# Stores of the table's products issued by ScalarE in place of SyncE, in a graph-attention kernel

**Profiler page.** One profiled execution on the slowest core, in us unless ns is written; L12 is line 12 of the kernel. 1 busy time (PEld: TensorE's weight loads), 2 busy tenths in 40 slices (PEclk: granted clock), 3 DMA queues, 4 the chain that ended last, 5 costly groups with the idle time before them and its releaser, 6 DMA issues.

```text
span 4075.3 us, 57811 instructions
## 1 busy us (share of the span) xinstructions
PE 2978.4 (73%) x10450; PEld 1456.9 (36%) x10451; DVE 1424.9 (35%) x3476; ACT 772.1 (19%) x1317; POOL 3064.8 (75%) x3236
## 2 busy tenths in 40 slices
PE   6987767777777777777777777777777777777776
PEld 4543333333333333333333333333333333333333
DVE  5444444444434444444432222222222222222223
ACT  4321111111111111111111111111111111111112
POOL 7777777777777777777777777777777777777776
PEclk8999899889889889898988989888888889888888
DMA  7444444444444444444444333333333333433432
GB/s 216 141 131 118 120 123 118 118 118 119 120 121 118 117 118 121 121 118 117 118 116 109 106 105 105 105 105 105 109 105 105 106 105 109 105 104 105 121 109 75
DMA packets 304783, 471.37 MB, mean 116 GB/s; under 512 B 80513, under 2 KB 146049, under 8 KB 304322
## 3 DMA queue, kind: packets, MB, share of 16 engines
q1 hardware_dynamic: 199794, 256.52, 21.4%
q0 software_dynamic: 103296, 211.76, 19.9%
q10 hardware_dynamic: 1360, 0.20, 0.0%
HBM read 448.32 MB, written 19.86 MB: 115 GB/s over the span
## 4 chain that ended last, share of the span: by engine, by line
POOL 68%; issue 22%; PE 5%; DMA 4%; POOLq 1%; DVE 0%; ACT 0%; SPq 0%; DVEq 0%
POOL rows L499 67%; DMA rows<-pq_dram,src_i 3%; PE banks L728 1%; PE banks L773 1%; DMA xa<-in_x_chunks_dram 1%; PE banks L744 1%; PE banks L782 1%; PE banks L693 1%; POOLq L515 1%; PE banks L759 0%; POOLq L516 0%; PE banks L736 0%; PE banks L753 0%; DMA pq_dram<-hidden 0%; ACT hidden L598 0%
## 5 line engine op out<-in xcount | busy, mean ns | idle before, releaser
L499 POOL DMA_INDIRECT rows<-pq_dram,src_i x3159 | 2991.2, 947 | 967.0 <-issue 948.5
L1019 DVE SCALAR_TENSOR_TENSOR hidden<-banks,bias_col,sloped 128x512 f32<-128x512 f32 x806 | 605.1, 751 | 2328.5 <-ACT sloped L636 1198.1
L744 PE MATMUL banks<-ident,rows 128*128 128x128 f32 x3159 | 549.5, 301 | 1023.9 <-DMA rows<-pq_dram,src_i 1022.7
L636 ACT ACTIVATE sloped<-banks,bias_col 128x512 f32<-128x512 f32 x806 | 553.9, 687 | 3206.8 <-PE banks L744 3139.9
L728 PE MATMUL banks<-hidden,a_wide 128*128 128x512 f32 x1612 | 954.4, 678 | 8.1 <-DVE hidden L1019 7.8
L773 PE MATMUL banks<-edge,w_fold 128*128 128x512 f32 x1612 | 938.3, 667 | 0.0
L744 PEld LDWEIGHTS banks<-ident,rows 128*128 128x128 f32 x3159 | 382.6, 150 | 1339.9 <-DMA rows<-pq_dram,src_i 1283.3
L782 PE MATMUL banks<-onehot,pk 128*128 128x512 bf16 x2418 | 688.6, 395 | 1.4 <-DVE onehot L1001 1.4
L782 PEld LDWEIGHTS banks<-onehot,pk 128*128 x2418 | 251.6, 104 | 650.2 <-issue 565.2
L773 PEld LDWEIGHTS banks<-edge,w_fold 128*128 128x128 f32 x1612 | 322.2, 218 | 263.9 <-issue 263.9
L1001 DVE TENSOR_SCALAR onehot<-dst_b,iota_f 128x512 bf16<-128x512 uint16 x806 | 295.8, 367 | 9.7 <-issue 3.5
(11 more groups left out here) (161 smaller groups left out, 696.7 us busy)
## 6 DMA issues: line engine op xcount, KB each, us to landing
dst_b<-in_dst_pairs_dram SPq DMA_DIRECT2D x403, 256.0 KB
edge<-in_edges_dram SPq DMA_DIRECT2D x403, 256.0 KB
rows<-pq_dram,src_i POOLq DMA_INDIRECT x3159
xa<-in_x_chunks_dram SPq DMA_DIRECT2D x25, 256.0 KB, 4.2
pq_dram<-hidden SPq DMA_DIRECT2D x25, 256.0 KB, 3.5
node_x<-in_x_blocks_dram SPq DMA_DIRECT2D x100, 64.0 KB
node_r<-in_x_rows_dram SPq DMA_DIRECT2D x100, 64.0 KB
y_dram<-node_y SPq DMA_DIRECT2D x100, 64.0 KB
```

The source lines that it names most:

```text
L499: pool.indirect_dma_start(to, None, source, bass.IndirectOffsetOnAxis(at, 0)).then_inc(s, 16)
L636: act.activation(sloped[:, h, 0:n], pre[2 * slot + h][:, 0:n], ACT.Identity, bias=bias_col[:, 1:2], scale=SLOPE).then_inc(s_sloped, 1)
L744: last = pe.matmul(pre[2 * slot + h][:, k * P:(k + 1) * P], rows[:, 2 * u + h, k, :], ident[:, :], is_transpose=True, start=False, stop=(k ...
L1019: dve.scalar_tensor_tensor(out=hidden[:, j, 0:n], in0=pre[j][:, 0:n], scalar=bias_col[:, 0:1], in1=sloped[:, h, 0:n], op0=ALU.add, op1=ALU ...
```

**Starting point.**

| | before |
|---|---|
| time, median of three runs | 4078.42 us (4077.43 to 4080.38) |
| time of the profiled execution | 4077.44 us |
| its span in the profile | 4075.3 us |
| busy: TensorE / VectorE / ScalarE / GpSimd | 73% / 35% / 19% / 75% |
| chain that ended last, by engine | GpSimd 68%, issue 22%, TensorE 5%, DMA 4% |

**Reference program.**

```python
h = x @ Wn + bn
q, k, v = x @ Wq + bq, x @ Wk + bk, x @ Wv + bv
eh = edge_attr_64 @ We + be
attn_in = concat([q[src], k[dst], eh])            # one row per edge
hmid = leaky_relu(attn_in @ A1 + b1, 0.2)
scores = leaky_relu(hmid @ A2 + b2, 0.2)
w = softmax(scores.mean(axis=-1), axis=0)         # over all edges
out = segment_sum(w[:, None] * v[dst], src)
y = layernorm(h + out) * gamma + beta
result = layernorm(x + y)
```

**Modification.** ScalarE issues the store of chunk c-1 behind its copies of round c, and SyncE issues no stores of products any more; behind its last load of a chunk SyncE waits for all copies of products before it goes on to the late weights.

```diff
             def table_step(c):
                 wait(sp, s_table, c - XA + 1)
                 sp.dma_start(xa[:, c % XA, :], x_chunks[c, :, :]).then_inc(s_xa[c % XA], 16)
-                if c >= XA:
-                    products_out(c - XA)
...
-            for c in range(chunks - XA, chunks):
-                products_out(c)
+            sp.wait_ge(s_pq, chunks)
             sp.dma_start(wv_sb[:, :], wv).then_inc(s_late, 16)
...
+            def products_out(c):
+
+                act.wait_ge(s_pq, c + 1)
+                act.dma_start(pq_dram[c * CW:(c + 1) * CW, :].rearrange("(j p) d -> p j d", p=P),
+                              pq_sb[:, c % WIDE, :, :]).then_inc(s_pq_out[c % WIDE], 16)
+
             for c in range(chunks):
                 table_step(c)
+                if c > 0:
+                    products_out(c - 1)
             middle(chunks - 1)
+            products_out(chunks - 1)
```

More of the change, by code:

```diff
@@ L387, in _ @@
             sp.dma_start(a1_in[:, :, :], A1.rearrange("(c p) n -> p c n", p=P)).then_inc(s_first, 16)
[L389 to L393, removed]
             def table_step(c):
```

**Outcome.** Run time stayed within half a per cent, down by 0.12%.

The changed kernel takes 4072.51 us (median of 22 runs, 4068.9 to 4075.16), the kernel before 4077.86 us (median of the 22 runs beside them): a ratio of 0.9988, with a 95% interval from 0.9983 to 0.9994. The span of the profiled execution fell from 4075.3 to 4068.6 us.

A forecast was written before the change was run, and what follows sets the result against it. GpSimd's 3159 product gathers, 1.247 us apiece, were taken to bound the kernel (3940 of 4078 us); an earlier first gather was counted as 4 us: 4078.4 - 4 = 4074.4 us, range 4071.2 to 4078.8.

The forecast's parts named there:

- The mechanism in the table stage: SyncE's queue while the table is built: a load waits behind a product store; alone it could go about 1.5 us earlier.
- The wait given back: TensorE's table steps: of 19.2 us waiting for node chunks, loads with a store ahead should give back some 5 to 10.
- the ceiling: Start of GpSimd's product gathers: an earlier table removes only the wait for TensorE beyond the issue gap, 4.52 - 0.30 = 4.2 us.
- most of it would be lost: Before the product gathers: GpSimd must first issue 64 raw-row gathers, 67.1 us busy and 23.5 idle, so little arrives; 4 us counted.
- a little more: GpSimd's early raw-row gathers: extra gain beyond 4.2 us if they themselves are held up less; no size given.
- The cost on ScalarE: ScalarE's 25 table rounds: each gains a store issue, 0.38 us on SyncE, and the last store goes one copy later.
- The slower case: ScalarE's 25 issues, 9.5 us, delay copies freeing TensorE's banks: first gather about 8 us later, 4086 us; over 0.2% slower: 0.03.

**Why the prediction was right, and where its sizes were off.**

The main cause of the measured gain: GpSimd, which issues 3159 gathers of products one after the other at an unchanged pace (3952.8 us from the first to the last before, 3953.0 after), could start the first one at 89.24 us instead of 95.56. It waits there for TensorE's first group of edges, which was done at 79.57 us instead of 94.69, because the loads of the table stage no longer stood behind a wait for a copy. The median fell by 5.35 us, from 4077.86 to 4072.51, with an interval from 2.4 to 6.9 us. The prediction named this path, said 4074.4 us with a range from 4071.2 to 4078.8 and a change within 0.2%; the measured time lies inside.

- The mechanism in the table stage was right: a load of node chunks stood in SyncE's queue behind a store that waited for a later copy. With the stores put back into SyncE's queue one chunk later TensorE waited 9.3 us for chunks, as in the changed kernel (9.1) and not as before (19.2); with the stores left on ScalarE and only the wait put back into SyncE's queue it waited 17.6 us. So the wait did it, and not a second queue. The Trainium skill, on the page "DMA: Bandwidth & Descriptors", section "Issuing engines are not separate DMA queues", says that the DMAs of all issuing engines run on the same 16 DMA engines, and that issuing from several saves only the time of the issue. The trace agrees in the main: with the stores one chunk later in SyncE's queue, 10.35 of the 14.19 us of the table's lead came without a second issuing engine, and 3.0 of the other 3.8 lie in TensorE's multiplications, at a lower granted clock.
- The wait given back was sized about right, the table's lead too small. The prediction said that 5 to 10 us of TensorE's waiting for chunks would come back; the wait fell by 10.1 us (19.2 to 9.1), and by 8.0 (16.3 to 8.3) in a second execution of each table stage (the two kernels with spare products behind the table). But the table was done 14.2 us sooner, and 12.1 in the second pair. The rest, about 4 us, for which the prediction had no term, is mostly TensorE's own busy time: its 200 multiplications took 49.7 us instead of 53.5 (50.5 instead of 54.7 in the second pair). In the first pair the granted clock was 0.76 and 0.72 between 40 and 60 us before, where TensorE waited 2 to 4 us at a time for chunks, and 1.00 after. This error did not touch the time, as the forecast rests on the ceiling below.
- That most of it would be lost was right, and for the reason given: the 64 early gathers, which GpSimd issues meanwhile, end at 88.9 us, so that 6.3 of 14.2 us arrive. TensorE's first group is done at 79.57 us, and where TensorE sets the start the gather follows it by 0.87 us (94.69 to 95.56 in the kernel before), so TensorE is ready 8.8 us too early. Shown by delay, with eight spare products on TensorE between the table and the edges: in the changed kernel its first group came 7.4 us later and the first product gather 0.56 us; in the kernel before 3.3 us later and the gather 3.3 us.
- The mis-sized term of the sum was the ceiling. The prediction took 4.52 - 0.30 = 4.2 us of waiting for TensorE and held the early gathers' time for nearly all issue. That wait went in full, but the early gathers also ended 2.1 us sooner (88.93 instead of 91.03 us): their own wait for the table's steps fell from 2.1 to 0.3 us, and their busy time from 67.1 to 66.7. Together that is 6.3 us at the first gather, where the prediction counted 4; it named the second part as "a little more" and gave it no size.
- The cost on ScalarE did not appear. The prediction reckoned with a store issue of 0.38 us in each of its 25 rounds and a last store one copy later. In the trace the store is issued while the round's third copy runs (the copy from 57.74 to 58.37 us, the issue at 57.89), and the last store is issued at 71.73 us, 0.04 us behind the end of the copy that it stores. ScalarE's shortest rounds are 1.72 us in both kernels. One cost of another kind appeared once: a copy at 32.25 us waited 1.32 us for an earlier store to land. The slower case, which rested on the issues, had no ground.

**What to carry to other kernels.**

A load belongs in front of, or in another queue than, a store that waits for work that comes later than the load's own condition; moving the store's wait by one chunk in the same queue brought 10.35 of the 14.19 us by which moving it to another engine made the table earlier, though its timed median was only 1.8 us under the kernel before, which is not clear of noise. Before the gain of a stage is summed, find the second engine that has to finish in that stage and read when it does: the gain ends there, and that engine's own waits inside the stage are part of the ceiling. A delay added to the kernel before and to the changed one shows directly whether a stage still sets the end.

**What the hardware showed that was not expected.**

- ScalarE's queue issued a store of 256 KB in 0.37 us while a copy of the same engine ran, and the shortest rounds stayed at 1.72 us.
- The pace of GpSimd's gathers is not the same in every execution: the median of one gather was 944 ns in four of the six traces and 947 ns in the other two, some 8 us from the first of 3159 gathers to the last, more than the change itself.
- Some early gathers take longer beside certain VectorE instructions. In the changed kernel, from the timeline in 58 to 74 us:

```profile
61.80 1.83 DVE L952 TENSOR_TENSOR_SCAN score<-score,sloped 1x806 f32<-1x806 f32 x1
62.41 2.04 POOL L490 DMA_INDIRECT rows<-in_x_rows_dram,src_i  x1 [0.30 <-issue]
```

The gather that starts under VectorE's scan takes 2.04 us instead of 0.94, and ends 0.82 us behind it; in the other five traces the gather under the same scan takes 1.97 us. Not every overlap does this: a gather at 71.62 us, 0.01 us behind the start of another VectorE instruction of 1.64 us, took 0.94. The Trainium skill, on the page "SBUF — State Buffer", section "SBUF: two separate sides", describes a port pair that VectorE and GpSimd share under an exclusive lock: of a VectorE instruction with two SBUF inputs and a GpSimd instruction that reads SBUF, the one that starts first holds it for its whole length, and the other waits. The trace fits that, with 2.04 against 0.94 us beside the scan, which has two such inputs; the lock itself no run here isolates.
